# A decoder block: kernel rows, Toeplitz load, shifts and convolution in two channel halves, with the fourth chunk of keys and values between the two convolutions

## The chip, the core and the metric

The kernel runs on one core of a Trainium2 chip. A core has five engines with their own instruction queues: TensorE (PE) for matrix products, VectorE (DVE), ScalarE (ACT), GpSimd (POOL) and SyncE (SP), which here only issues DMAs. They wait for each other through semaphores. The metric is the device time of one execution in microseconds (us). A profile is one such execution, recorded instruction by instruction.

## The reference

One decoder layer for 16 sequences of 128 tokens with 128 channels. Three sublayers follow each other, each ended by a layer norm:

```python
# 1. state-space sublayer: layer norm over channels, then per channel d a linear recurrence over 64 states
xn = (x - mu) / jnp.sqrt(var + LN_EPS) * ln_gamma + ln_beta
dt = jnp.exp(log_dt)
dA = jnp.exp(-jnp.exp(log_A) * dt[:, None])
dB = B_param * dt[:, None]
def step(h, u):
    h = dA * h + dB * u[..., None]
    y = jnp.einsum('dn,bdn->bd', C_param, h) + D_param * u
    return (h, y)
# y over time, then  x + (y @ W_out.T + b_out)
x = _layernorm(x + attn(x))
# 2. cross attention: 16 heads of 8 channels; keys and values from ctx_1024
x = _layernorm(x + xattn(x, ctx, ctx, mask))
# 3. gated feed-forward, 128 -> 512 -> 128, with quantised weights and activations
x = _layernorm(x + ffn(x))
```

The recurrence is linear and does not depend on the data, so for each channel it equals a convolution over time with a kernel of 128 taps, k_d(t) = sum over n of C*dB*dA^t, plus D at t = 0.

## The kernel before, in words

The program is written by hand: every engine has one list of instructions in a fixed order, and every wait is written out. Nothing reorders the lists, so the order in the code is the order on each queue.

**Kernel rows.** ACT computes powers of the decay (lines 297 and 299). PE turns them into the taps by 128 small matmuls, one per channel (lines 746 to 750, tile PB[2]); f32 matmuls show as two records each. ACT copies the result to `KS` (line 329). Four DMAs, two from SP and two from ACT (`store_kernel`, line 160), write it to the DRAM buffer `kpad`, which has 31 zero rows ahead of the taps (line 183 writes them from `zrow`, counted by `kz_dma`). SP waits for all four stores (line 188) and then reads `kpad` back with overlapping rows into `Tz`, 2 MB, which gives a 32-wide Toeplitz block per channel (line 189).

**Input.** DVE takes the layer norm's statistics, POOL the reciprocal square roots, ACT and DVE the standardised input, which ends in `U[:, 0, d, b]` (signal `z_ready`). `U` has four slots of time shifted by 0, 32, 64 and 96 steps: DVE copies slot 1 in three pieces (line 542), ACT slots 2 and 3 in four pieces of half the channels each (`shift`, line 320), and POOL clears the rest (line 221).

**Keys and values.** The context is projected in four chunks of four sequences (lines 754 to 764), each a key matmul of 512 columns and four value matmuls. ACT copies each chunk out (`keys_evac`, line 307): chunks 0 and 1 as they are, with DVE making the four head-masked copies `KM` (line 549), and chunks 2 and 3 by four masked copies on ACT. Chunk c reuses the PSUM tiles of chunk c-2, so its matmuls wait for that chunk's copies (lines 757 and 758).

**Convolution.** PE waits for `wsum_ready` and for the third value copy, does one small product `ones x wsum` (line 769; `wsum` holds absolute sums of the feed-forward weights), then waits for the shifts, the cleared rows and `Tz` (lines 770 to 773) and runs 128 matmuls, one per channel, 256 records (lines 774 to 777). After that PE adds the output bias into four PSUM tiles (`out_bias`), and DVE turns the result by 32x32 transposes (`turn`, line 564), which the output projection (`out_weights`) reads. DVE's first residual (line 575) is the first instruction behind both.

**The rest** (attention over eight pairs of sequences, feed-forward) is not touched.

Of the kernel before, what the change touches and what calls it, by code (L numbers as in the profile page):

```python
# [5 lines left out]
B, T, D = 16, 128, 128  # L6
# [3 lines left out]
L, NL = 32, 4  # L10
# [7 lines left out]
def program(nc, xrev, xprm, ctxT, mask, rmask, heads_w, ssm, drow, rows, wfn, out):  # L18
# [10 lines left out]
    with ctx:  # L29
        def sb(name, shape, dt=f32):  # L30
            return ctx.enter_context(nc.sbuf_tensor(name, shape, dt))

        def sem(name):
            return ctx.enter_context(nc.semaphore(name))

        def sems(names):
            return [sem(n) for n in names.split()]

        kpad = nc.dram_tensor("kpad", [4, KROWS * 32], f32, kind="Internal").ap()

        neghalf = sb("neghalf", [128, B])
        ones = sb("ones", [128, 128])
        zrow = sb("zrow", [4, (L - 1) * 32])
# [14 lines left out]
        X2 = sb("X2", [128, B, D])  # L62
        P1 = X2[0:NS + 1, :, :]
        P2 = sb("P2", [NS + 1, 8, D])
        KS = sb("KS", [128, 16, 32])
        Tz = sb("Tz", [128, 4, L, 32])
        U = sb("U", [128, NL, D, B])
        yT = sb("yT", [128, B, NL, L])
        xp = sb("xp", [128, B, D])
# [16 lines left out]
        Eb = Tz[:, :, :, :].rearrange("p c r d -> p c (r d)")  # L86
        RD = sb("RD", [128, 32])

        free = U[:, :, :, :].rearrange("p i d b -> p (i d b)")
# [48 lines left out]
        kp_dma, tz_dma = sems("kp_dma tz_dma")  # L138
# [21 lines left out]
        def store_kernel(eng, c):  # L160

            eng.dma_start(kpad[c:c + 1, (L - 1) * 32:].rearrange("a (q n) -> (a q) n", q=8),
                          KS[32 * c:32 * c + 8, :, :].rearrange("q r d -> q (r d)")).then_inc(kp_dma, 16)

        block = ctx.enter_context(nc.Block())

# [1 line left out]
        @block.sync  # L168
        def _(sp):
            sp.dma_start(ss[:, :, :], ssm).then_inc(ld_ssm, 16)  # L170
            sp.dma_start(xin[:, 0:4, :], xrev[:, 0:4, :]).then_inc(ld_x[0], 16)
            sp.dma_start(cbd[NS:NS + 1, :], drow).then_inc(ld_ssm, 16)
            for i in range(1, 4):
                sp.dma_start(xin[:, 4 * i:4 * i + 4, :], xrev[:, 4 * i:4 * i + 4, :]).then_inc(ld_x[i], 16)
            sp.dma_start(rowsB[:, :, :].rearrange("p a d -> p (a d)"),
                         rows.to_broadcast([128, 3 * D])).then_inc(ld_rows, 16)
            sp.dma_start(Ws[:, :, :], heads_w).then_inc(ld_w, 16)
            sp.dma_start(rowmask[:, :], rmask).then_inc(ld_rmask, 16)
            for c in range(2):
# [3 lines left out]
            sp.dma_start(kpad[:, 0:(L - 1) * 32], zrow[:, :]).then_inc(kz_dma, 16)  # L183
            sp.wait_ge(ks_ready, 1)
            sp.wait_ge(kz_dma, 16)
            for c in range(2):
                store_kernel(sp, c)
            sp.wait_ge(kp_dma, 16 * 4)
            sp.dma_start(Tz[:, :, :, :].rearrange("p c r d -> p c (r d)"),
                         bass.AP(kpad.tensor, 0, [[32, 128], [KROWS * 32, 4], [1, L * 32]])).then_inc(tz_dma, 16)  # L190
            sp.dma_start(xp[:, :, :], xprm).then_inc(ld_xp, 16)
            sp.dma_start(mk8[:, :], mask).then_inc(ld_mask, 16)

            for n in range(PAIRS):
                sp.wait_ge(y_ready, 2 * n + 2)
# [94 lines left out]
        def _(act):  # L290
# [10 lines left out]
            def standardise(x, i, bs, terms, rs, nb, ready):  # L301
                act.wait_ge(terms, i + 1)
                for b in bs:
                    ins = a.activation(x[:, b, :], x[:, b, :], ACT.Identity, scale=rs[:, b:b + 1], bias=nb[:, b:b + 1])  # L304
                ins.then_inc(ready, 1)

            def keys_evac(c):
                act.wait_ge(k_proj, c + 1)
                keys = PB[c % 2][:, :].rearrange("p (b t) -> p b t", b=4)
                if c < 2:  # L310
                    a.activation(KT[:, 4 * c:4 * c + 4, :], keys, ACT.Copy).then_inc(k_ready, 1)
                else:
# [7 lines left out]
            def shift(half, i):  # L320

                act.wait_ge(z_ready, 4)
                s = slice(64 * half, 64 * half + 64)
                a.activation(U[0:T - L * i, i, s, :], U[L * i:T, 0, s, :], ACT.Copy).then_inc(u_act, 1)  # L324

            standardise(xin, 0, range(0, 4), nb0_ready, rs0, nb0, xhat_ready)
            standardise(xin, 1, range(4, 8), nb0_ready, rs0, nb0, xhat_ready)
            act.wait_ge(k_done, 1)
            a.activation(KS[0:104, :, :], PB[2][0:104, :].rearrange("p (r d) -> p r d", d=32), ACT.Copy).then_inc(ks_ready, 1)
            act.wait_ge(ks_ready, 1)  # L330
            act.wait_ge(kz_dma, 16)
            for c in range(2, 4):
                store_kernel(act, c)
            act.dma_start(Wf[:, :, :], wfn).then_inc(ld_f, 16)
            keys_evac(0)
            shift(0, 2)
            shift(0, 3)
            shift(1, 2)
            shift(1, 3)
            act.wait_ge(ld_rmask, 16)  # L340
            for c in range(1, 4):
                keys_evac(c)

            def x1T_evac(i):
                act.wait_ge(x1t_done, i + 1)
# [123 lines left out]
        def _(dve):  # L469
# [18 lines left out]
                ins.then_inc(signal, 1)  # L488


            v.memset(PB[2][:, :], 0.0).then_inc(pb_zero, 1)

            k = mark(v.memset(P1[NS:NS + 1, 1:16, :], 0.0))
            k = mark(v.memset(P1[NS:NS + 1, 0, :], 1.0))
# [241 lines left out]
        def _(pe):  # L736
            t = nc.tensor

            def mm(o, l, r, start=True, stop=True):
                return t.matmul(o, l, r, start=start, stop=stop)  # L740
# [1 line left out]

            pe.wait_ge(pow_ready, 24)
            pe.wait_ge(p2_ready, 1)
            pe.wait_ge(pb_zero, 1)
            for c in range(32):
                for j in range(4):
                    d = 32 * j + c
                    ins = mm(PB[2][32 * j:32 * j + 8, :].rearrange("p (r d) -> p r d", d=32)[:, :, c],
                             P2[:, :, d], P1[:, :, d])  # L750
            ins.then_inc(k_done, 1)

            pe.wait_ge(ld_w, 16)
            for c in range(4):
# [5 lines left out]
                if c == 1:  # L760
                    pe.wait_ge(ks_ready, 1)
                for b in range(4):
                    ins = mm(PB[3 - c % 2][:, 128 * b:128 * b + 128], ctxs[:, c, 128 * b:128 * b + 128], Wv)
                ins.then_inc(v_proj, 1)

            pe.wait_ge(wsum_ready, 1)
# [3 lines left out]
            pe.wait_ge(u_dve, 3)  # L770
            pe.wait_ge(u_act, 4)
            pe.wait_ge(u_zero, 4)
            pe.wait_ge(tz_dma, 16)
            for c in range(32):
                for j in range(4):
                    ins = mm(PA[32 * j:32 * j + 32, 64 * c:64 * c + 64].rearrange("p (b i) -> p i b", i=NL),
                             Tz[:, j, :, c], U[:, :, 32 * j + c, :])
            ins.then_inc(conv_done, 1)
            pe.wait_ge(k_ready, 4)
            pe.wait_ge(vc_ready, 4)  # L780
            pe.wait_ge(mw_ready, 1)
# [235 lines left out]
```

## Time and profile before

| | |
|---|---|
| median of 3 runs | 167.99 us (167.67 to 168.63) |
| the profiled execution's own time | 169.66 us |
| its span, first to last instruction | 167.9 us |
| busy: PE / DVE / ACT / POOL | 117.2 / 124.4 / 107.5 / 65.6 us |
| mean granted TensorE clock | 0.878 of full speed |

The span is 1.76 us shorter than the profiled execution's own time; what lies around it is start and end. No engine is busy all the time, so the time is set by a chain of waits. The stage that the change touches ends at about 40 us, with DVE's first residual.

### The profile page before, as it was taken

Reading aid. Unit: us, or ns where it says so; the run is one execution under the profiler, and the core shown is the slowest. Engines: PE = TensorE matmul, PEld = TensorE weight load, DVE = VectorE, ACT = ScalarE, POOL = GpSimd, SP = SyncE. Lnnn points to the kernel's source line nnn. Section 1 sums busy time; section 2 is a strip of 40 time slices with the busy share of each in tenths; the row PEclk is TensorE's granted clock in tenths of the full one; section 3 lists DMA queues with packets and bytes.
Section 4 is the critical chain, followed back from the end, with each engine's and each line's share of the span. In section 5 each row is a group of like instructions: output and inputs, shape, how many; then the busy total and the mean of one; then the engine's idle time right before and its main releaser. Section 6 shows DMA issues by size and latency. Waiting matters only on the chain.

```text
span 167.9 us, 4831 instructions
## 1 busy us (share of the span) xinstructions
PE 117.2 (70%) x1908; PEld 85.8 (51%) x1908; DVE 124.4 (74%) x375; ACT 107.5 (64%) x191; POOL 65.6 (39%) x103
## 2 busy tenths in 40 slices
PE   0026975998583888899999989867249866665540
PEld 0025654995451676676877767734027443334430
DVE  6699999825936334559889798796687999999831
ACT  3596399600466556587777856826758989997420
POOL 8389992001663001024344264042110555555552
PEclk9999998589879569999999999999855999998555
DMA  4880589300000000000000000000000000010000
GB/s 82 263 318 19 147 266 425 125 4 0 0 0 4 0 0 4 4 2 4 4 2 4 4 4 0 4 0 0 4 0 2 2 31 31 31 35 31 31 31 31
DMA packets 3583, 8.18 MB, mean 49 GB/s; under 512 B 645, under 2 KB 1798, under 8 KB 3434
## 3 DMA queue, kind: packets, MB, share of 16 engines
q1 hardware_dynamic: 3386, 7.07, 12.3%
q10 hardware_dynamic: 176, 0.82, 1.5%
q8 instruction: 15, 0.25, 0.5%
q14 instruction: 6, 0.05, 0.1%
HBM read 6.75 MB, written 1.13 MB: 47 GB/s over the span
## 4 chain that ended last, share of the span: by engine, by line
DVE 36%; PE 34%; ACT 18%; issue 4%; POOL 3%; DMA 2%; SPq 1%; DVEq 0%; POOLq 0%
PE PA L740 15%; PE PB L740 13%; ACT Tz L363 7%; DVE st L484 6%; DVE sm L683 5%; DVE U L675 5%; DVE U L696 3%; ACT x L304 2%; PE PB L943 2%; DMA cbd<-drow 2%; ACT U L324 2%; DVE mv L487 2%; DVE U L613 2%; DVE Tz L595 2%; ACT KM L314 1%
## 5 line engine op out<-in xcount | busy, mean ns | idle before, releaser
L363 ACT ACTIVATE Tz<-PA 128x2048 f32<-128x2048 f32 x16 | 30.1, 1879 | 15.6 <-PE PA L740 15.6
L595 DVE TENSOR_SCALAR Tz<-Tz 128x1024 f32<-128x1024 f32 x32 | 21.6, 698 | 12.1 <-ACT Tz L363 12.1
L740 PE MATMUL PA<-QT,KM 32*128 32x128 f32 x512 | 20.5, 300 | 3.6 <-ACT Tz L363 3.6
L740 PEld LDWEIGHTS PA<-QT,KM 32*128 32x128 f32 x512 | 17.4, 202 | 7.6 <-issue 7.6
L943 PE MATMUL PB<-Ws,U 128*128 128x128 f32 x64 | 12.0, 334 | 11.3 <-ACT U L434 11.2
L740 PE MATMUL PB<-Tz,vx 128*32 128x128 f32 x512 | 18.0, 281 | 1.2 <-DVE Tz L595 1.2
L249 POOL COPY vx<-Vc 128x128 f32<-128x128 f32 x16 | 8.6, 537 | 23.2 <-PE PB L740 22.5
L943 PEld LDWEIGHTS PB<-Ws,U 128*128 128x128 f32 x64 | 8.5, 166 | 14.6 <-ACT U L434 14.6
L304 ACT ACTIVATE x<-x,nb,rs 128x128 f32<-128x128 f32 x20 | 8.7, 514 | 10.8 <-POOL nb L262 10.8
L740 PEld LDWEIGHTS PB<-Tz,vx 128*32 128x32 f32 x512 | 13.3, 112 | 3.9 <-DVE Tz L595 1.7
L740 PE MATMUL PB<-x1T,Ws 128*128 128x256 f32 (+1 forms) x24 | 12.4, 604 | 3.6 <-ACT Vc L317 2.5
L265 POOL TENSOR_SCALAR ve<-mv 128x2 f32<-128x2 f32 x8 | 3.4, 428 | 27.2 <-DVE mv L487 27.2
L434 ACT ACTIVATE U<-U,sm 128x512 f32<-128x512 f32 x16 | 10.7, 714 | 4.5 <-DVE sm L689 4.5
L740 PE MATMUL PA<-Wt,xqT 128*128 128x512 bf16 x32 | 10.9, 439 | 3.4 <-DVE U L613 2.5
L740 PE MATMUL PB<-X,P 65*8 65x16 f32 x256 | 3.3, 223 | 13.0 <-ACT X L299 11.4
L284 POOL TENSOR_SCALAR U<-U,mv,rs 128x128 f32<-128x128 f32 x14 | 11.3, 804 | 1.4
L231 POOL TENSOR_SCALAR ve<-mv 128x4 f32<-128x4 f32 (+1 forms) x9 | 3.1, 350 | 21.9 <-DVE mv L487 21.6
L675 DVE TENSOR_TENSOR U<-U,PA 128x512 f32<-128x512 f32 x16 | 10.1, 669 | 2.0 <-ACT U L426 2.0
L426 ACT ACTIVATE U<-PA,cg 128x512 f32<-128x512 f32 x16 | 10.3, 682 | 1.7 <-PE PA L740 1.7
L441 ACT ACTIVATE hq<-PB 128x512 bf16<-128x512 f32 x16 | 9.5, 594 | 2.0 <-PE PB L943 2.0
L277 POOL TENSOR_SCALAR ve<-mv 128x2 f32<-128x2 f32 x8 | 1.8, 227 | 21.7 <-DVE mv L487 21.7
L683 DVE TENSOR_REDUCE sm<-U 128x2 f32<-128x1024 f32 x8 | 9.8, 1219 | 0.2
(107 smaller groups left out, 268.2 us busy)
## 6 DMA issues: line engine op xcount, KB each, us to landing
Tz<-kpad SPq DMA_DIRECT2D x1, 2048.0 KB, 10.8
x<-xrev SPq DMA_DIRECT2D x4, 256.0 KB, 4.1
x1T<-ctxT SPq DMA_DIRECT2D x2, 512.0 KB, 7.7
xp<-xprm SPq DMA_DIRECT2D x1, 1024.0 KB, 12.9
out<-U SPq DMA_DIRECT2D x8, 128.0 KB, 1.9
Wf<-wfn ACTq DMA_DIRECT2D x1, 768.0 KB, 4.8
Ws<-heads_w SPq DMA_DIRECT2D x1, 384.0 KB, 6.9
rowsB<-rows SPq DMA_DIRECT2D x1, 192.0 KB, 6.4
```

Source lines behind the costliest of these rows:

```text
L284: ins = g.tensor_scalar(yo[:, n % 2, bb, :], s3[:, n % 2, bb, :], mv3[:, n % 2, bb, 0:1], rs3[:, n % 2, bb:bb + 1], ALU.subtract, ALU.mult)
L304: ins = a.activation(x[:, b, :], x[:, b, :], ACT.Identity, scale=rs[:, b:b + 1], bias=nb[:, b:b + 1])
L363: a.activation(Eb[:, h:h + 2, :].rearrange("p u k -> p (u k)"), PA[:, :], ACT.Exp, scale=float(DH) ** -0.5).then_inc(exped, 1)
L426: a.activation(th[:, m % 2, :], PA[:, 1024 * (m % 2):1024 * (m % 2) + 512], ACT.Silu, scale=cg[:, m:m + 1]).then_inc(th_ready, 1)
L434: a.activation(hm[:, bb, :], hp[:, n % 2, bb, :], ACT.Copy, scale=sm[:, n % 2, 3, bb:bb + 1], bias=MAGIC).then_inc(hm_ready, 1)
L441: a.activation(hq[:, (m // 2) % 2, m % 2, :, :], PB[m % 2][:, :].rearrange("p (c t) -> p c t", c=4), ACT.Copy, bias=-MAGIC).then_inc(hq_re ...
L484: k = mark(v.bn_stats(st[:, b, :], x[:, b, :]))
L595: v.tensor_scalar(Eb[:, u % 4, :], Eb[:, u % 4, :], E50, EM50, ALU.min, ALU.max).then_inc(clipped, 1)
L675: v.tensor_tensor(hp[:, n % 2, bb, :], th[:, bb, :], PA[:, o + 512:o + 1024], ALU.mult).then_inc(h_ready, 1)
L683: need(mark(v.tensor_reduce(s[:, 0, :], hp[:, n % 2, :, :], AX.X, ALU.max, apply_absolute_value=True)))
L740: return t.matmul(o, l, r, start=start, stop=stop)
L943: ins = t.transpose(PB[m % 2][:, 128 * c:128 * c + 128], hm[:, m % 2, 128 * c:128 * c + 128], idt)
```

## The change

Channel d is 32j + c with j from 0 to 3 and c from 0 to 31. Half 0 is c below 16, half 1 the rest. Everything from the taps to the convolution is done per half: `KS`, `kpad` and `Tz` get a half index, `kpad` has 8 rows of 16-wide taps, the taps of half 1 go to PB[3], there are two copies to `KS`, eight stores of 8 KB, two loads of `Tz` of 1 MB each, six copies of slot 1 on DVE, and the four `shift` copies take a half each as before, now as four blocks of 256 elements. The convolution of half 0 stands on PE ahead of the fourth chunk of keys and values, that of half 1 behind it and behind the `wsum` product. On ACT the first `KS` copy comes between the two groups of standardised input, and the second chunk's copies come between the shifts of the two halves.

```diff
-        kpad = nc.dram_tensor("kpad", [4, KROWS * 32], f32, kind="Internal").ap()
+        kpad = nc.dram_tensor("kpad", [8, KROWS * 16], f32, kind="Internal").ap()
-        KS = sb("KS", [128, 16, 32])
-        Tz = sb("Tz", [128, 4, L, 32])
+        KS = sb("KS", [128, 2, 16, 16])
+        Tz = sb("Tz", [128, 2, 4, L, 16])
...
+        def channels(u, h):
+            return u.rearrange("p (j h c) b -> p j h (c b)", j=4, h=2)[:, :, h, :]
+        def store_kernel(eng, h, c):
+            eng.dma_start(kpad[4 * h + c:4 * h + c + 1, (L - 1) * 16:].rearrange("a (q n) -> (a q) n", q=8),
+                          KS[32 * c:32 * c + 8, h, :, :].rearrange("q r d -> q (r d)")).then_inc(kp_dma[h], 16)
...
 SP
-            sp.wait_ge(ks_ready, 1)
             sp.wait_ge(kz_dma, 16)
-            for c in range(2):
-                store_kernel(sp, c)
-            sp.wait_ge(kp_dma, 16 * 4)
-            sp.dma_start(Tz[:, :, :, :].rearrange("p c r d -> p c (r d)"),
-                         bass.AP(kpad.tensor, 0, [[32, 128], [KROWS * 32, 4], [1, L * 32]])).then_inc(tz_dma, 16)
+            for h in range(2):
+                sp.wait_ge(ks_ready, h + 1)
+                for c in range(4 if h == 0 else 2):
+                    store_kernel(sp, h, c)
+                sp.wait_ge(kp_dma[h], 16 * 4)
+                sp.dma_start(Tz[:, h, :, :, :].rearrange("p j r d -> p j (r d)"),
+                             bass.AP(kpad.tensor, 4 * h * KROWS * 16, [[16, 128], [KROWS * 16, 4], [1, L * 16]])
+                             ).then_inc(tz_dma[h], 16)
...
 DVE
-            for q in range(3):
-                v.tensor_copy(U[L * q:L * q + L, 1, :, :], U[L * q + L:L * q + 2 * L, 0, :, :]).then_inc(u_dve, 1)
+            for h in range(2):
+                for q in range(3):
+                    v.tensor_copy(channels(U[L * q:L * q + L, 1], h),
+                                  channels(U[L * q + L:L * q + 2 * L, 0], h)).then_inc(u_dve, 1)
-            dve.wait_ge(conv_done, 1)
+            dve.wait_ge(conv_done, 2)
...
 PE
+            def convolve(h):
+                pe.wait_ge(u_dve, 3 * h + 3)
+                pe.wait_ge(u_act, 2 * h + 2)
+                pe.wait_ge(tz_dma[h], 16)
+                for c in range(16 * h, 16 * h + 16):
+                    for j in range(4):
+                        ins = mm(PA[32 * j:32 * j + 32, 64 * c:64 * c + 64].rearrange("p (b i) -> p i b", i=NL),
+                                 Tz[:, h, j, :, c % 16], U[:, :, 32 * j + c, :])
+                ins.then_inc(conv_done, 1)
+            keys_values(0)
+            keys_values(1)
+            keys_values(2)
+            pe.wait_ge(u_zero, 4)
+            convolve(0)
+            keys_values(3)
             pe.wait_ge(wsum_ready, 1)
             pe.wait_ge(const_set, 3)
             pe.wait_ge(vc_ready, 3)
             mm(PB[3][:, 0:3], ones[:, :], wsum[:, :]).then_inc(wsum_done, 1)
+            convolve(1)
```

PE's queue from the taps to the convolution, before (`PB2<-X2,P2` are the tap matmuls, `x1T,Ws` and `Ws,x1T` a chunk's keys and values, `PA<-U,Tz` the convolution):

```order
L740 MATMUL PB2<-X2,P2 8x16 x128
L740 MATMUL PB0<-x1T,Ws 128x512
L740 MATMUL PB3<-Ws,x1T 128x128 x4
L740 MATMUL PB1<-x1T,Ws 128x512
L740 MATMUL PB2<-Ws,x1T 128x128 x4
L740 MATMUL PB0<-x1T,Ws 128x512
L740 MATMUL PB3<-Ws,x1T 128x128 x4
L740 MATMUL PB1<-x1T,Ws 128x512
L740 MATMUL PB2<-Ws,x1T 128x128 x4
L740 MATMUL PB3<-wsum,ones 128x3
L740 MATMUL PA<-U,Tz 32x4x16 x128
```

The same stretch of PE's queue in the changed kernel:

```order
L754 MATMUL PB2<-X2,P2 8x16 x64
L754 MATMUL PB3<-X2,P2 8x16 x64
L754 MATMUL PB0<-x1T,Ws 128x512
L754 MATMUL PB3<-Ws,x1T 128x128 x4
L754 MATMUL PB1<-x1T,Ws 128x512
L754 MATMUL PB2<-Ws,x1T 128x128 x4
L754 MATMUL PB0<-x1T,Ws 128x512
L754 MATMUL PB3<-Ws,x1T 128x128 x4
L754 MATMUL PA<-U,Tz 32x4x16 x64
L754 MATMUL PB1<-x1T,Ws 128x512
L754 MATMUL PB2<-Ws,x1T 128x128 x4
L754 MATMUL PB3<-wsum,ones 128x3
```

Half of the convolution has moved ahead of the fourth chunk; the other 64 matmuls follow the `wsum` product.

SP's queue from the zero rows on, before:

```order
L183 DMA kpad<-zrow 4x992
L162 DMA kpad<-KS 8x512 x2
L189 DMA Tz<-kpad 128x4x1024
L191 DMA xp<-xprm 128x2048
L192 DMA mk8<-mask 128x16
```

The same stretch of SP's queue in the changed kernel:

```order
L187 DMA kpad<-zrow 8x496
L166 DMA kpad<-KS 8x256 x4
L194 DMA Tz<-kpad 128x4x512
L166 DMA kpad<-KS 8x256 x2
L194 DMA Tz<-kpad 128x4x512
L197 DMA xp<-xprm 128x2048
L198 DMA mk8<-mask 128x16
```

SP stores all of the first half itself; its two stores of the second half, the second load and `xp` now stand behind the first load. ACT stores the other two of the second half.

## Rows read from the trace of the kernel before

**Rows 1.** The chain that ended last, 26 to 40 us: start us, us, what.
```profile
26.47 2.42 ACT KM L314 x4
...
29.53 0.56 PE PB L740 x2
30.08 6.62 PE PA L740 x240
36.70 3.24 PE PB L740 x12
39.96 0.43 DVE x L575
```

**Rows 2.** DMA issues of the page: destination<-source, KB, us from issue to landing.
```profile
Tz<-kpad SPq DMA_DIRECT2D x1, 2048.0 KB, 10.8
...
Wf<-wfn ACTq DMA_DIRECT2D x1, 768.0 KB, 4.8
```

**Rows 3.** Timeline of instructions, 11 to 34 us: start us, us, engine, line, operation.
```profile
11.43 2.75 PE L740 MATMUL PB<-X,P 65*8 65x16 f32 x223 [11.43 <-ACT X L299]
...
21.20 4.29 ACT L324 ACTIVATE U<-U 64x1024 f32<-64x1024 f32 x4 [0.56 <-DVE U L536]
...
22.22 1.02 PE L740 MATMUL PB<-x1T,Ws 128*128 128x512 f32 x2
...
23.08 1.05 PE L740 MATMUL PB<-Ws,x1T 128*128 128x128 f32 x8
...
32.23 0.96 DVE L560 TENSOR_SCALAR Wf<-Wf 128x1536 f32<-128x1536 f32 x1
```

**Rows 4.** Line 740 by stretch: us, PE busy (count), weight loads busy (count), PEclk, DMA share, GB/s.
```profile
24.20:26.50 2.30, 0.00 (x0) 0.00 (x0) 1.00 0.96 367
...
28.00:29.00 1.00, 1.00 (x6) 0.73 (x4) 0.50 1.09 455
```

**Rows 5.** Tile Tz by stretch: us, busy of PE, weight loads, DVE, ACT, PEclk.
```profile
31.00:32.00 1.00, 1.00 (x48) 1.00 (x44) 0.00 (x0) 0.00 (x0) 0.50 0.23 75
...
34.60:35.00 0.40, 0.40 (x30) 0.40 (x24) 0.00 (x0) 0.00 (x0) 0.77 0.00 0
35.00:36.00 1.00, 1.00 (x57) 1.00 (x53) 0.00 (x0) 0.00 (x0) 1.00 0.06 16
```

**Rows 6.** Two PSUM copies of ACT, groups by form: busy us, mean ns | idle before.
```profile
L355 ACT ACTIVATE QT<-PB 128x256 f32<-128x256 f32 x3 | 1.2, 384 | 2.8 <-PE PB L740 2.8
...
L329 ACT ACTIVATE KS<-PB 104x512 f32<-104x512 f32 x1 | 0.6, 597 | 1.4 <-PE PB L740 1.4
```

**Rows 7.** Waits of SP's queue: total us, times, longest us.
```profile
SPq L185 <- DMA kpad<-zrow: 6.2, 1, 6.2
...
SPq L189 <- DMA kpad<-KS: 1.5, 1, 1.5
```

**Rows 8.** Timeline of SP's issues.
```profile
6.99 0.33 SPq L183 DMA_DIRECT2D kpad<-zrow  x1
...
16.97 0.63 SPq L162 DMA_DIRECT2D kpad<-KS  x2
...
19.11 0.39 SPq L189 DMA_DIRECT2D Tz<-kpad  x1
```

**Rows 9.** DMA queues by packets, MB, share of 16 engines: 20.5-21, 21-22, 23-25, 26-27 us.
```profile
q10 hardware_dynamic: 31, 0.19, 95.8%
...
q1 hardware_dynamic: 14, 0.06, 25.9%
...
q1 hardware_dynamic: 136, 0.56, 93.0%
...
q1 hardware_dynamic: 101, 0.41, 101.2%
```

**Rows 10.** Lines 542 and 249: duration ns min/median/max, first and last start us.
```profile
L542 DVE COPY U<-U x3: 1217/1222/1948, 21.2 to 24.4; 32x2048 f32<-32x2048 f32 x3
...
L249 POOL COPY vx<-Vc x4: 296/746/1241, 23.3 to 26.2; 128x128 f32<-128x128 f32 x4
```

More of the change, by code:

```diff
@@ L37, in sems @@
             return [sem(n) for n in names.split()]
-        kpad = nc.dram_tensor("kpad", [4, KROWS * 32], f32, kind="Internal").ap()
+        kpad = nc.dram_tensor("kpad", [8, KROWS * 16], f32, kind="Internal").ap()
         neghalf = sb("neghalf", [128, B])
         ones = sb("ones", [128, 128])
-        zrow = sb("zrow", [4, (L - 1) * 32])
+        zrow = sb("zrow", [8, (L - 1) * 16])
         Ws = sb("Ws", [128, 6, 128])
@@ L85, in program @@
         vx = sb("vx", [128, 2, 2, H * 32 + 16])
-        Eb = Tz[:, :, :, :].rearrange("p c r d -> p c (r d)")
+        Eb = Tz[:, :, :, :, :].rearrange("p h j r d -> p (h j r d)").rearrange("p (u k) -> p u k", u=4)
         RD = sb("RD", [128, 32])
@@ L137, in program @@
         kz_dma = sem("kz_dma")
-        kp_dma, tz_dma = sems("kp_dma tz_dma")
+        kp_dma, tz_dma = [sem(f"kp_dma{h}") for h in range(2)], [sem(f"tz_dma{h}") for h in range(2)]
         var0, rstd0, nb0_ready, nb1_ready, xhat_ready, z_ready, u_dve, u_act, pb_zero = sems("var0 rstd0 nb0_ready nb1_ready xhat_ready z_ready u_dve u_act pb_zero")
@@ L182, in _ @@
             sp.wait_ge(const_set, 1)
-            sp.dma_start(kpad[:, 0:(L - 1) * 32], zrow[:, :]).then_inc(kz_dma, 16)
-            sp.wait_ge(ks_ready, 1)
+            sp.dma_start(kpad[:, 0:(L - 1) * 16], zrow[:, :]).then_inc(kz_dma, 16)
             sp.wait_ge(kz_dma, 16)
-            for c in range(2):
-                store_kernel(sp, c)
-            sp.wait_ge(kp_dma, 16 * 4)
-            sp.dma_start(Tz[:, :, :, :].rearrange("p c r d -> p c (r d)"),
-                         bass.AP(kpad.tensor, 0, [[32, 128], [KROWS * 32, 4], [1, L * 32]])).then_inc(tz_dma, 16)
+            for h in range(2):
[6 more added lines that the diff above has]
+                             ).then_inc(tz_dma[h], 16)
             sp.dma_start(xp[:, :, :], xprm).then_inc(ld_xp, 16)
@@ L318, in keys_evac, with shift, kernel_evac @@
                              ACT.Copy).then_inc(vc_ready, 1)
-            def shift(half, i):
+            def shift(h, i):
                 act.wait_ge(z_ready, 4)
-                s = slice(64 * half, 64 * half + 64)
-                a.activation(U[0:T - L * i, i, s, :], U[L * i:T, 0, s, :], ACT.Copy).then_inc(u_act, 1)
+                a.activation(channels(U[0:T - L * i, i], h), channels(U[L * i:T, 0], h), ACT.Copy).then_inc(u_act, 1)
+            def kernel_evac(h):
+                act.wait_ge(k_done, h + 1)
+                a.activation(KS[0:104, h, :, :], PB[2 + h][0:104, 0:256].rearrange("p (r d) -> p r d", d=16),
+                             ACT.Copy).then_inc(ks_ready, 1)
             standardise(xin, 0, range(0, 4), nb0_ready, rs0, nb0, xhat_ready)
+            kernel_evac(0)
             standardise(xin, 1, range(4, 8), nb0_ready, rs0, nb0, xhat_ready)
-            act.wait_ge(k_done, 1)
-            a.activation(KS[0:104, :, :], PB[2][0:104, :].rearrange("p (r d) -> p r d", d=32), ACT.Copy).then_inc(ks_ready, 1)
-            act.wait_ge(ks_ready, 1)
+            kernel_evac(1)
+            act.wait_ge(ks_ready, 2)
             act.wait_ge(kz_dma, 16)
             for c in range(2, 4):
-                store_kernel(act, c)
+                store_kernel(act, 1, c)
             act.dma_start(Wf[:, :, :], wfn).then_inc(ld_f, 16)
@@ L337, in _ @@
             shift(0, 3)
+            keys_evac(1)
             shift(1, 2)
@@ L340, in _ @@
             act.wait_ge(ld_rmask, 16)
-            for c in range(1, 4):
-                keys_evac(c)
+            keys_evac(2)
+            keys_evac(3)
             def x1T_evac(i):
@@ L488, in stats @@
                 ins.then_inc(signal, 1)
-            v.memset(PB[2][:, :], 0.0).then_inc(pb_zero, 1)
+            for h in range(2):
+                v.memset(PB[2 + h][:, 0:256], 0.0).then_inc(pb_zero, 1)
             k = mark(v.memset(P1[NS:NS + 1, 1:16, :], 0.0))
@@ L540, in _ @@
             dve.wait_ge(z_ready, 4)
-            for q in range(3):
-                v.tensor_copy(U[L * q:L * q + L, 1, :, :], U[L * q + L:L * q + 2 * L, 0, :, :]).then_inc(u_dve, 1)
+            for h in range(2):
+                for q in range(3):
+                    v.tensor_copy(channels(U[L * q:L * q + L, 1], h),
+                                  channels(U[L * q + L:L * q + 2 * L, 0], h)).then_inc(u_dve, 1)
             dve.wait_ge(ld_f, 16)
@@ L744, in _, with keys_values @@
             pe.wait_ge(p2_ready, 1)
[L745 to L751, printed above, removed]
+            pe.wait_ge(pb_zero, 2)
+            for h in range(2):
+                for c in range(16):
+                    for j in range(4):
+                        d = 32 * j + 16 * h + c
+                        ins = mm(PB[2 + h][32 * j:32 * j + 8, 0:256].rearrange("p (r d) -> p r d", d=16)[:, :, c],
+                                 P2[:, :, d], P1[:, :, d])
+                ins.then_inc(k_done, 1)
             pe.wait_ge(ld_w, 16)
-            for c in range(4):
+            def keys_values(c):
                 pe.wait_ge(ld_ctx[c // 2], 16)
@@ L759, in _ @@
                 mm(PB[c % 2][:, :], Wk, ctxs[:, c, :]).then_inc(k_proj, 1)
-                if c == 1:
-                    pe.wait_ge(ks_ready, 1)
+                if c == 0:
+                    pe.wait_ge(ks_ready, 2)
                 for b in range(4):
@@ L764, in _ @@
                 ins.then_inc(v_proj, 1)
+            def convolve(h):
[3 more added lines that the diff above has]
+                for c in range(16 * h, 16 * h + 16):
+                    for j in range(4):
+                        ins = mm(PA[32 * j:32 * j + 32, 64 * c:64 * c + 64].rearrange("p (b i) -> p i b", i=NL),
[7 more added lines that the diff above has]
+            keys_values(3)
             pe.wait_ge(wsum_ready, 1)
@@ L769, in _ @@
             mm(PB[3][:, 0:3], ones[:, :], wsum[:, :]).then_inc(wsum_done, 1)
[L770 to L778, printed above, removed]
+            convolve(1)
             pe.wait_ge(k_ready, 4)
```

3 lines of the change are left out of this document (removed).

## The prediction

> **What bounds the kernel now.** First the chain of waits [rows 1]: it says which work decides the stage. PE's `wsum` product starts at 29.53, the convolution runs from 30.08 to 36.70, then bias and the first output products lead to DVE's first residual at 39.96. Ahead of `wsum` stands ACT, with the masked key copies (2.42 us) of the third chunk, the value copy behind them, and ahead of both the four shifts, 21.20 to 25.49 [rows 3]. Second, the DMA issues: the chain does not show that a second condition falls at the same moment. `Tz` is issued at 19.11 [rows 8] and lands 10.8 us later [rows 2], at 29.9. So the convolution has two gates, ACT's work (30.08) and the load (29.9), and taking away one alone gains nothing. Third, PE's stretches: from 24.13 (23.08 + 1.05 [rows 3]) PE has nothing, and 24.20 to 26.50 is empty [rows 4]. That is the room for half a convolution. Fourth, the clock: after that hole PE runs at 0.50 of full speed, the 1.2 GHz level, from 28 on [rows 4], and through the convolution until about 34.7 [rows 5].
>
> **Convolution, the term that gains.** 256 records take 6.62 us [rows 1]. A 1 us stretch at half clock counts 48, one at full clock 57 [rows 5], a ratio of 0.84. With 4.65 us at half clock (30.08 to about 34.73) and the rest at full, 256 = x(4.65 * 0.84 + 1.97), so x = 43.6 a us: 128 records take 2.95 us at full clock, 3.5 at half. I take 3.2 for the second half. The first half fits the hole: shifts of half 0 end about 1.07 * 2 after 21.20, DVE's three copies by about 24.3 (below), PE is free at 24.13. Conv 0 then ends near 27.3, the fourth chunk (1.02 + 1.05, overlapped, about 1.9, from [rows 3]) near 29.2, still before ACT wants its keys at about 29.3 (26.47 + 2.42 + the value copy). If the load of half 0 holds conv 0 back by more than about one us, that cover begins to go.
>
> **ACT's gate.** The same copies stand ahead of the third value copy as before, two shifts and the second chunk having changed places. The one `KS` copy of 597 ns becomes two, each about the 384 ns of a 256-column copy [rows 6]. The first of these delays the second group of standardised input by at most 0.38 and so `z_ready`; DVE is mostly behind ACT there, so I take 0.15 (0 to 0.38). Hence `wsum` ends at 30.25 and conv 1 starts no earlier.
>
> **The load's gate.** This is the uncertain term, and it is one serial chain on SP's queue.
> - The zero rows, queued behind the context loads, were issued at 6.99 and waited for 6.2 us after the issue [rows 7, 8]: SP is free at 13.5. The taps of half 0 are done by 11.43 + 2.75 * 128/223 = 13.0 [rows 3], their copy by about 13.5.
> - Four stores at 0.63/2 each [rows 8] end at 14.8; the wait for stores lasted 1.5 after SP's own two [rows 7], so load 0 is issued at about 16.1.
> - First data: after the issue at 19.11 SP's queue moved nothing up to 21.0 and 14 packets in 21 to 22 [rows 9], so 2.0 us of latency: 18.1.
> - A packet of 4 KB took 0.93 * 2 * 16/136 = 219 ns at 23 to 25, and 1.012 * 16/101 = 160 at 26 to 27 [rows 9]. No row has 2 KB packets of this buffer. Half of these is 80 to 110 ns; if the time goes by the packet and not by the byte, 160 to 219; less than 80 would need engines faster than any row here. I take 100, nearer to the slow end of the byte reading, because each load runs through its own early phase, which was the slow one. An engine has 32 packets: 3.2 us.
> - `Wf`, now beside load 0, has 128 packets of 6 KB at 0.958 * 0.5 * 16/31 = 247 ns [rows 9], 8 an engine, 2.0 us. The last engine trails: 512 packets at the mean of 219 and 160 from 21.4, plus 0.7 of `Wf` left, end at 28.2 against 29.9 seen, 1.7 for 2 MB, so 0.85 for 1 MB. Load 0 lands at 18.1 + 3.2 + 2.0 + 0.85 = 24.15.
> - SP's two stores of half 1 stand behind it on the queue. That a small store waits for bulk ahead of it is what the zero rows showed. With 0.6 for them, load 1 is issued at 24.75 and lands at 24.75 + 2.0 + 3.2 + 0.85 = 30.8. With 80 ns it is 29.5 and does not bind; with 110, 31.4.
>
> So conv 1 starts at 30.8, 0.55 behind ACT's gate, and ends at 34.0 instead of 36.70: 2.7 us earlier.
>
> The Trainium skill, page "DMA: Bandwidth & Descriptors", section "Anatomy of one DMA", puts a DMA at about 2.0 us plus its bytes at 436 GB/s, fitted on GpSimd's queue. By it each 1 MB load takes an estimated 4.4 us and conv 1 would start at ACT's gate, which is the first rival below. The trace disagrees for this buffer: 6.8 by the formula, 10.8 measured [rows 2].
>
> **Behind it.** Bias and first output products take the same 3.24 us on PE [rows 1], so the first residual moves with conv 1, to 37.25. DVE hides behind this: it was free at 33.19 (32.23 + 0.96 [rows 3]). Six copies of about 1217/2 + 80 ns replace three, plus 0.25 in all. One of the old three took 1948 against 1217, and POOL's copies 296 to 1241 in the same stretch [rows 10], so the two engines delay each other; in the worst case all four POOL copies, 3.0 us, fall between DVE's. DVE is then late by 0.25 to 3.25. Its two transposes (1.3 us before the residual) must start by about 35.9, so up to 2.7 is hidden, and the worst case costs 0.55. I take DVE 1 us late, at nothing. The page "SBUF — State Buffer" of the Trainium skill, section "SBUF: two separate sides", says why: such a copy and a GpSimd instruction share a port pair by an exclusive lock for the whole instruction. By it more, shorter copies mean more handovers; the 0.55 is the most it would add here.
>
> ACT's last value copy, which the bias waits for, ends near 32.4 and is hidden by conv 1. `xp` stands behind load 1 as it stood behind the one load; 64 KB an engine at 160 ns per 4 KB is 2.6 us more, about 33.4, and the residual needs it at 37. Different strides of weights (`Tz`) and of PSUM writes have no row; their counts and sizes are the same, so I cost them at nothing, with 0.2 either way. The rest of the program hangs on this stage's end and moves as a whole.
>
> Sum: -6.62 + 3.2 for the convolution on the path, + 0.17 for ACT's slip, + 0.55 for the load = -2.7. Against the profiled execution, 169.66 (span 167.9 and 1.76 around it), that is 166.96. The median of the runs was 167.99, 1.67 below that execution, so the forecast there is **165.3**. On its own it spans 164.3 to 166.4 (packets of 90 to 115 ns, conv 1 at either clock).
>
> **Rivals.**
> - The load does not bind (packets of 80 ns, or less latency). Conv 1 starts at 30.25 at full clock, since PE has fewer holes: ends at 33.2, -3.5, **164.5**. For it: the rate at 26 to 27. Against: the slow first 4 us of the old load.
> - The clock falls before conv 1. PE still has a hole, from 29.2 to 30.8 with only `wsum` in it, and after the hole of 2.4 us the clock fell. Conv 1 takes 3.5, and the bias, until the clock is back, costs some half of its 2.7 us more: +1.7 on the forecast, **167.0**. Against: half of the convolution now fills the old hole.
> - Slower: packets cost their time each, not by the byte. The chain is 18.1 + 2.0 + 0.85 + 0.6 + 2.0 + 0.85 = 24.4 plus 64 packets. Conv 1 must start by 33.5 to break even, so the point is 142 ns. At 160 load 1 lands at 34.6 and the time is **169.1**; at 219 it lands at 38.4, 172.9. For it: 1024 packets move what 512 did, from the same few rows. Against: the old time fell from 219 to 160 with the same packet size, so size alone does not set it.
> - The change does not do what it says: load 0 is late, conv 0 stands in front of the fourth chunk and holds it. Also PE's taps stopped for 1.5 us after record 223; if that stop fell within half 0, everything on SP moves by 1.5. With load 0 near 27 and load 1 near 33.5 nothing is left of the gain: **168**.
>
> **Chances.** Forecast 0.42, free load 0.22, clock 0.13, packets 0.13, blocked chunk 0.10. A measurement of this kernel tells about 0.5%, 0.84 us, from no change: faster is below 167.15, slower above 168.83. Faster: 0.42 + 0.22 + 0.07 of the clock case + 0.05 of the blocked one = 0.76; slower: 0.10 of the packets' and 0.02 of the blocked chunk's; the rest, 0.12, same. The range goes from 163.4 (free load, and a better clock in the scores behind) to 168.6; outside are most of the packet case and little below.
>
> **What would show it.** In the changed profile: conv 0 starts at 24 to 25, right behind the third chunk; load 0 is issued near 16 and lands near 24; load 1 is issued within a us of that and lands at 29.5 to 31.5; conv 1 starts when it lands, not before 30.2, and takes about 3 us; the bias follows without a wait; the first residual is at 36.5 to 38. PEclk stays at full speed between 25 and 30. I am wrong if load 1 lands after 33, if PE stands at conv 0 beyond 26, or if DVE's transposes start after 36.

## The result and the profile after

The changed kernel took 163.63 us in the median of four runs (163.2 to 166.37), the kernel before 167.83 in the runs beside it. The ratio is 0.9728, 95% interval 0.9668 to 0.9788: faster by 2.7%. Times the median of before this is 163.3 us, 2 us below the forecast and just below the low end of the range, 163.4. Two repeats gave 0.9775 and 0.9827, so the gain is there each time, at 1.7 to 2.7%. Ratios leave out executions over 1.5% above the fastest of their kernel, on either side, as the first profiled one of the changed kernel (166.37 us, with TensorE at half clock from 31 us on), so a ratio can differ from that of the medians. The rows "after" below are from a repeat of the same kernel (span 162.4 us, own time 164.16), and that first execution comes back further down.

The chain that ended last in the changed kernel, 25 to 35 us (start us, us, what), answers to [rows 1]:

```profile
25.46 2.42 ACT KM L320 x4
27.89 0.49 ACT Vc L323
28.38 0.14 issue
28.52 0.35 PE PB L754 x2
28.87 2.51 PE PA L754 x118
31.38 3.24 PE PB L754 x12
34.62 0.02 issue
34.64 0.43 DVE x L589
```

The chain has the same members as before and still begins with ACT's key copies; no DMA stands in it. The convolution on it takes 2.51 us and not 6.62, the bias and first output products the same 3.24.

Executions differ before the stage begins, too, so the stage is measured from ACT's first shift to the first residual. Before that was 21.20 to 39.96, 18.8 us [rows 1, 3]. The timeline of the changed kernel (start us, us, engine, line, operation) answers to [rows 3] and [rows 8]:

```profile
15.54 0.40 SPq L194 DMA_DIRECT2D Tz<-kpad  x1
16.61 0.59 ACTq L344 DMA_DIRECT2D Wf<-wfn  x1
20.15 2.13 ACT L329 ACTIVATE U<-U 64x1024 f32<-64x1024 f32 x2 [0.57 <-DVE U L548]
20.78 0.39 SPq L194 DMA_DIRECT2D Tz<-kpad  x1
23.10 2.33 PE L754 MATMUL PA<-U,Tz 128*32 128x64 f32 x128 [0.44 <-DVE U L555]
28.80 2.58 PE L754 MATMUL PA<-U,Tz 128*32 128x64 f32 x128
```

From 20.15 to 34.64 it is 14.5 us: the stage is 4.3 us shorter, and the medians differ by 4.2. The rest of the program moved as a whole: from the first residual to the end of the span it is 127.8 us, before 127.9. The first half of the convolution stands at 23.10, held by DVE's copies and not by its load; the second follows the `wsum` product at once.

The DMA issues (KB, us from issue to landing) answer to [rows 2]; the two loads took 5.0 and 6.9 us, of which the row gives the median:

```profile
Tz<-kpad SPq DMA_DIRECT2D x2, 1024.0 KB, 6.0
...
Wf<-wfn ACTq DMA_DIRECT2D x1, 768.0 KB, 6.6
```

Load 0 had landed at 20.5 and load 1 at 27.7, 1.2 us ahead of the second convolution.

### The profile page after: what moved, and what is told of

Its sections match the earlier page's. It is cut to its first block, busy times and chain, and to the rows that moved or that the text cites. A ratio compares the mean times of both kernels' runs of the same rounds, so it can differ in the third digit from the quotient of the medians.

```text
span 164.6 us, 4839 instructions
## 1 busy us (share of the span) xinstructions
PE 113.5 (69%) x1905; PEld 82.5 (50%) x1908; DVE 124.8 (76%) x379; ACT 107.5 (65%) x192; POOL 64.2 (39%) x103
## 4 chain that ended last, share of the span: by engine, by line
DVE 37%; PE 33%; ACT 17%; issue 5%; POOL 3%; DMA 2%; SPq 1%; DVEq 0%; POOLq 0%
PE PB L754 15%; PE PA L754 12%; ACT Tz L374 7%; DVE st L495 6%; DVE sm L697 5%; DVE U L689 5%; DVE U L710 3%; ACT U L329 2%; DVE mv L498 2%; PE PB L966 2%; DMA cbd<-drow 2%; DVE U L627 2%; DVE Tz L609 2%; ACT x L310 1%; ACT KM L320 1%
## 5 line engine op out<-in xcount | busy, mean ns | idle before, releaser
L754 PE MATMUL PA<-QT,KM 32*128 32x128 f32 x512 | 19.9, 294 | 3.2 <-ACT Tz L374 3.2
L754 PEld LDWEIGHTS PA<-QT,KM 32*128 32x128 f32 x512 | 16.8, 195 | 7.4 <-issue 7.4
L966 PE MATMUL PB<-Ws,U 128*128 128x128 f32 x64 | 10.8, 304 | 12.9 <-ACT U L445 12.9
L966 PEld LDWEIGHTS PB<-Ws,U 128*128 128x128 f32 x64 | 7.4, 151 | 16.2 <-ACT U L445 16.2
L271 POOL TENSOR_SCALAR ve<-mv 128x2 f32<-128x2 f32 x8 | 3.4, 427 | 27.2 <-DVE mv L498 27.2
L754 PE MATMUL PA<-Wt,xqT 128*128 128x512 bf16 x29 | 9.4, 414 | 3.9 <-DVE U L627 2.5
```

Of the source, the lines that this page charges most:

```text
L966: ins = t.transpose(PB[m % 2][:, 128 * c:128 * c + 128], hm[:, m % 2, 128 * c:128 * c + 128], idt)
```

## The experiments

After the result there were three theories for the two microseconds more than forecast. (1) The load does not bind, since SP's and ACT's transfers are served in the order of their issue and `Wf` had been counted twice. (2) The new layout of `Tz` makes each record of the convolution cheaper. (3) The clock alone: the filled hole keeps TensorE at 2.4 GHz. Rivals to the whole were that the split alone gives the gain, and that only the moved half matters.

**The changed kernel again.** Two repeats without an edit, beside other runs of the kernel before.

> The changed kernel once more, for a second profile, since the first one had TensorE at half clock from 31.0 to 37.6 us and the time of its other runs was about 3 us lower. Theory A (half of the convolution left the path, and TensorE no longer drops to half clock ahead of the bias): about 163.4 us, convolution 1 from 29.6 to about 32.6, the eight bias records in about 2.8 us where the first profile had 4.7, first residual near 36.5 to 37. Theory B (the clock falls in every execution and the gain comes from the attention and feed-forward behind): bias again 4.7 us, first residual near 39.

> The changed kernel a third time, beside the others on one chip. About 163.7 us; first residual 15 us after z_ready where the clock stays at full speed between 30 and 35, 18 where it falls.

Measured: 163.79 us, ratio 0.9775 [0.9698, 0.9851], and 164.19, 0.9827 [0.9777, 0.9877]. The stage took 14.5 us in both; in the first profiled execution it had been 18.3. Its chain shows where those 3.8 us went:

```profile
29.65 1.01 PE PA L754 x43
30.66 1.04 issue
31.70 2.37 PE PA L754 x79
34.08 5.10 PE PB L754 x12
39.18 0.02 issue
39.20 0.43 DVE x L589
```

PE stopped for 1.04 us within the second convolution with nothing to wait for that the profile shows; then the rest ran at a granted clock of 0.50 (31 to 32, 33 to 34), and the bias took 5.10 instead of 3.24 at a mean of 0.63. That is the rival "the clock falls", in one of the three executions of this kernel that were profiled. In the other two the clock stayed at 1.00 from 20 to 39.7.

**Split, but nothing moved ahead.** Both convolutions behind the fourth chunk and the `wsum` product.

```diff
             keys_values(2)
-            pe.wait_ge(u_zero, 4)
-            convolve(0)
             keys_values(3)
 ...
             mm(PB[3][:, 0:3], ones[:, :], wsum[:, :]).then_inc(wsum_done, 1)
+            pe.wait_ge(u_zero, 4)
+            convolve(0)
             convolve(1)
```

> Rows, loads, shifts and convolution in halves as in the changed kernel, but both convolutions behind the fourth chunk and the wsum product, where the one convolution stood before. Theory A (filling the hole pays): the gain goes; wsum at about 29.4, convolution 29.6 to 36, 167 to 168 us. Theory B (earlier and finer loads and copies pay by themselves): stays within 0.5 of 163.4.

Measured: 166.75 us, ratio 0.9999 [0.9955, 1.0044]. In the total the split alone is worth nothing that can be told; what pays there is the half in PE's hole. In the one profile, though, the stage is 17.7 us against 18.8 before: the convolution took 5.77 us and not 6.64, and the `wsum` product ran at full clock. The 18.8 are from the one profile before, of an execution of 169.66 us where the others took 167.67 to 168.63, so its stage may be a long one. Tile `Tz` by stretch (us; busy and records of PE, weight loads, DVE, ACT; clock; DMA) shows the layout's rate at either level:

```profile
30.00:31.00 1.00, 1.00 (x49) 1.00 (x44) 0.00 (x0) 0.00 (x0) 0.50 0.00 0
31.00:32.00 1.00, 1.00 (x48) 1.00 (x44) 0.00 (x0) 0.00 (x0) 0.50 0.00 0
32.00:33.00 1.00, 1.00 (x69) 1.00 (x63) 0.00 (x0) 0.00 (x0) 0.92 0.00 0
33.00:34.00 1.00, 1.00 (x73) 1.00 (x67) 0.00 (x0) 0.00 (x0) 1.00 0.09 16
```

At half clock the new layout counts 48 as the old one did [rows 5]; at full clock 73 against the old 57 [rows 5]. A record counts in every stretch that it reaches into, so the rates are lower: by the starts of the records 37.5 a us in both layouts at half clock, and at full clock 55 (128 in 2.33 us) against 43 (256 in 5.93 us, the next run). So there is more than the clock, but only at full clock.

**The hole filled in the kernel before.** Five idle matmuls of 256 columns keep PE busy there.

```diff
+                if c == 3:
+                    for f in range(5):
+                        mm(PA[:, 256 * f:256 * f + 256], Wk, ctxs[:, 0, 0:256])
```

> The kernel before with five idle matmuls of 256 columns (about 2.1 us at full clock) in TensorE's hole ahead of the fourth chunk; they write PSUM that the convolution overwrites, nothing else is changed. Theory A with the clock as a second part of the gain: TensorE stays at full clock through the convolution, 256 records in about 5.9 instead of 6.6 us, 0.7 to 1.5 us faster than before, 166.3 to 167.1 us. Rival (only the moved work counts, the clock nothing): 167.8, no change. Rival (the clock is the whole gain): about 163.5.

Measured: 167.21 us, ratio 0.9984 [0.9922, 1.0046]. The convolution now ran at full clock throughout and took 5.93 us instead of 6.62, the stage 17.9 instead of 18.8. In the total 0.9 us of 168 stays within the interval. Theory 3 alone fails: by these two profiles the clock gives 0.9 of the 4.3 us. Half of 5.93 is 2.97, which is the prediction's 2.95 for 128 records at full clock; the changed kernel needs 2.33.

**Four steps of weights in one convolution.** The kernel with the filled hole again, with the weights read at steps of 64, 32, 16 and 1 elements; the right taps are left out.

```diff
+            flat = Tz[:, :, :, :].rearrange("p c r d -> p (c r d)")
...
+                step = (64, 32, 16, 1)[c // 8]
+                    base = 512 * j + c
-                             Tz[:, j, :, c], U[:, :, 32 * j + c, :])
+                             flat[:, base:base + 31 * step + 1:step], U[:, :, 32 * j + c, :])
```

> The kernel before with its hole on PE filled, so that the convolution runs at full clock, and with the convolution's weights read from Tz at four different steps: 64 elements (256 bytes) for channels c 0 to 7, 32 (128 bytes, the step of the kernel before) for 8 to 15, 16 (64 bytes, the step of the changed kernel) for 16 to 23, and 1 for 24 to 31; 64 records each. This leaves the right taps out, so the output is not the reference's; the work is the same in count and size. Theory (the step between weight elements in SBUF sets the rate at full clock): at 32 the section takes 64/43 = 1.5 us, at 16 it takes 64/55 = 1.17 us, at 64 it is at least 1.5, at 1 at most 1.17. Rival (the new layout's gain came from something else, as the order of channels, the PSUM tile or the neighbours): all four sections take the same time, about 1.5 us.

Measured: one run, 170.19 us, with the convolution at full clock from 30.16 to 36.14. By the starts of their first records the sections took 2.00, 1.41, 1.50 and 1.07 us; the third has a stop at 34.3 in it and is about 1.2 without. Weight loads of tile `Tz`, taken in a stretch inside each of the four sections (ns min/median/max, first and last start us):

```profile
L740 PEld LDWEIGHTS PA<-U,Tz x56: 195/251/316, 30.2 to 31.9; 128*32 128x32 f32 x56
```

```profile
L740 PEld LDWEIGHTS PA<-U,Tz x57: 170/203/230, 32.2 to 33.4; 128*32 128x32 f32 x57
```

```profile
L740 PEld LDWEIGHTS PA<-U,Tz x34: 133/152/170, 33.6 to 34.2; 128*32 128x32 f32 x34
```

```profile
L740 PEld LDWEIGHTS PA<-U,Tz x60: 110/110/148, 35.0 to 35.8; 128*32 128x32 f32 x60
```

The median falls from 251 through 203 and 152 to 110 ns, with the step alone. The same two middle values stand in the real layouts, the whole convolution with the old `Tz` at full clock (the filled hole) and with the new one:

```profile
L740 PEld LDWEIGHTS PA<-U,Tz x256: 152/203/230, 28.5 to 34.2; 128*32 128x32 f32 x128
```

```profile
L754 PEld LDWEIGHTS PA<-U,Tz x256: 132/153/177, 23.1 to 31.1; 128*32 128x32 f32 x128
```

The rival, four equal sections, falls, and theory 2 stands: 32 weights a partition that lie 64 bytes apart load faster than 32 that lie 128 bytes apart. The Trainium skill, page "TensorE: Matmul & The Clock Gate", section "LDWEIGHTS (loading the stationary operand)", has a weight load's time follow from the count of columns alone. The trace disagrees for these f32 weights: 32 columns took 110 to 251 ns by their step.

**Late rows.** SP waits for the taps of both halves before its first store.

```diff
             sp.wait_ge(kz_dma, 16)
+            sp.wait_ge(ks_ready, 2)
             for h in range(2):
```

> The changed kernel, but SP waits for both halves' kernel rows before it stores the first; loads, order and copies as in the changed kernel. Load 0 is then issued some 2 us later (near 18.5 to 19 instead of 15.4 to 16.7). Theory A (both loads had 2 to 3 us of slack against their convolution, so the early half of the rows is not what pays): load 0 lands near 24, load 1 near 28 to 29, time within 1 us of the changed kernel, 163.4 to 164.8. Rival (as the prediction had it, the load chain is the tight term): conv 1 waits for load 1, 165.5 or more.

Measured: 167.1 us in the median of six runs between 164.0 and 168.16, the stage 17.1 us in the profiled one. The first reading, that load 0 has so much slack that its rows need not be early, fell. The timeline shows both convolutions late, and the order of the issues is turned round: `Wf` at 17.99, load 0 at 19.49.

```profile
17.99 0.59 ACTq L345 DMA_DIRECT2D Wf<-wfn  x1
19.49 0.40 SPq L195 DMA_DIRECT2D Tz<-kpad  x1
...
26.51 3.62 PE L755 MATMUL PA<-U,Tz 128*32 128x64 f32 x128 [2.84 <-DVE U L556]
26.76 0.39 SPq L195 DMA_DIRECT2D Tz<-kpad  x1
...
32.90 2.33 PE L755 MATMUL PA<-U,Tz 128*32 128x64 f32 x128 [0.69 <-DMA Tz<-kpad]
```

The 2.84 us ahead of the first convolution are put down to DVE, the releaser that the profile found last; load 1's issue at 26.76, behind stores that wait for load 0, says that it was the load. The second convolution is named as waiting for its load in plain words. The first also ran at half clock (3.62 us).

**Late rows, with `Wf` issued early.** The same wait, and ACT issues `Wf` ahead of its second `KS` copy.

```diff
             standardise(xin, 1, range(4, 8), nb0_ready, rs0, nb0, xhat_ready)
+            act.dma_start(Wf[:, :, :], wfn).then_inc(ld_f, 16)
             kernel_evac(1)
...
-            act.dma_start(Wf[:, :, :], wfn).then_inc(ld_f, 16)
```

> The changed kernel with SP waiting for the taps of both halves before its first store (as in the run with late rows), but with ACT issuing Wf ahead of its second KS copy, near 15, so that Wf is through before load 0 is issued near 19.4. Theory (the late rows cost because load 0 then stands behind Wf, not because 3 us of lead are needed): load 0 lands near 24, conv 0 starts near 24.2, load 1 lands near 29, conv 1 is not held by it; from z_ready to the first residual 14.5 to 15.5 us, and about 164.5 us in all. Rival (the early rows pay by themselves): load 0 lands near 26, conv 0 waits 2 us or more, from z_ready to the first residual stays near 17 us, and 167 in all.

Measured: 164.68 us, ratio 0.9884 [0.9804, 0.9964], the stage 14.5 us. `Wf` was issued at 11.77, load 0 at 17.80, and the loads took 5.1 us in the median:

```profile
17.80 0.39 SPq L195 DMA_DIRECT2D Tz<-kpad  x1
...
22.48 0.39 SPq L195 DMA_DIRECT2D Tz<-kpad  x1
...
22.80 2.34 PE L755 MATMUL PA<-U,Tz 128*32 128x64 f32 x128
```

The rows are late, and nothing is lost in the stage. So what the late rows had cost was load 0's place behind `Wf`, as the theory said; the rival (early rows pay by themselves, stage near 17) fell.

**What is left in the stage.** Three edits to gain more, or to see what the remaining holes cost: three idle matmuls between the fourth chunk and the `wsum` product; the `wsum` product behind the second convolution; and that with each bias product waiting for its own PSUM tile alone and DVE's rounding of `Wf` put behind its third residual.

```diff
             keys_values(3)
+            for f in range(3):
+                mm(PA[:, 1024 + 256 * f:1280 + 256 * f], Wk, ctxs[:, 0, 0:256])
```

```diff
+            convolve(1)
             pe.wait_ge(wsum_ready, 1)
...
-            convolve(1)
```

```diff
-            for i in range(4):
-                out_bias(i)
+            pe.wait_ge(k_ready, 3)
+            out_bias(0)
+            pe.wait_ge(mw_ready, 1)
+            out_bias(3)
+            pe.wait_ge(k_ready, 4)
+            out_bias(1)
+            pe.wait_ge(vc_ready, 4)
+            out_bias(2)
```

> The changed kernel with three idle matmuls of 256 columns (about 1.3 us) in the hole that is left between the fourth chunk and the wsum product. Theory A: in executions where the clock would have fallen at 31 it stays up, so the slowest runs go (166 us no longer seen) and the median is 163.0 to 163.4. Rival (the clock at that place does not depend on this hole): times and spread as in the changed kernel.

> The changed kernel with the wsum product behind convolution 1 instead of ahead of it; nothing else is changed. Theory A (in the changed kernel convolution 1 stands only behind ACT's third value copy, through the wsum product; its own conditions, shifts and load 1, are met by 27): convolution 1 follows the fourth chunk at about 27.9 and ends near 30.3, the bias then waits for ACT's last value copy near 32, so about 0 to 0.5 us faster than the changed kernel where its clock stays up. Rival (load 1 or the shifts gate convolution 1): it still starts at 29.6 or later and nothing changes.

> As e7, and the four bias products each wait only for the PSUM tile that they write (order 0, 3, 1, 2), and VectorE rounds the feed-forward weights behind its third residual instead of ahead of its first transpose. Theory A: bias from 30.7 to about 33.2, transposes from 31, first residual 2 us earlier against z_ready than in the changed kernel with the clock up (about 13 instead of 15.0 us), 161 to 162 us. Rival (the stage's end is no longer what the rest waits for): no faster than the changed kernel.

Measured: 163.77, ratio 0.9768 [0.9688, 0.9847], stage 14.9; 166.37, 0.9855 [0.9787, 0.9923], 15.3; 163.52, 0.9733 [0.9655, 0.981], 14.6. Each was expected to gain, and none can be told apart from the changed kernel as a gain; the second has the longest median of them, and the first still had an execution of 166.91 us. The chain of the second shows why an earlier start did not help:

```profile
27.20 1.06 PE PA L754 x48
28.26 1.15 issue
29.41 1.50 PE PA L754 x69
30.91 0.33 PE PB L754 x2
...
31.66 1.29 DVE Wf L572 x3
32.98 0.04 DVE Wf L574
33.02 0.84 issue
33.85 0.72 DVE yT L579
```

The second convolution begins at 27.2 instead of 28.9, but PE stops for 1.15 us in the middle with no releaser, and DVE's rounding of `Wf`, now late, stands in front of the transposes. In the third the stop was 1.22 us, in the first 0.31. The profile names no wait for these stops, but they have a common place and a common forerunner. They come 49 records into the second half when it stands behind the `wsum` product, 52 when it does not, and 43 with six idle records ahead of it, which is one place in PE's list; the tap matmuls stop after record 223 in every profile. And PE goes on 2.2 to 2.9 us after a 16 KB packet of a queue of the kind `instruction` has begun: 27.19 and 29.41 us in the second of these runs, 13.35 and 15.72 at the taps before. In the changed kernel, 27 to 28 us:

```profile
q8 instruction: 1, 0.02, 5.8%
```

It began at 27.47, and PE stopped at that place for 0.2 us, until 29.83; in the other repeat PE passed it 2.5 us behind the packet without a stop. The sooner the second half starts after that packet, the longer the stop: 1.15 and 1.22 us at a start 0.1 us ahead of it, 1.04 at 0.2 us behind it, 0.3 at 1.1, 0.2 at 1.3, none at 1.7. So PE seems to wait there for its next instructions, and most of what an earlier start gains is lost to that wait. No run here moved the packet: this is inferred, not shown.

## Why the prediction was right or wrong

**Right: the structure of the stage.** Two gates at the same moment [rows 1, 2], the hole on PE [rows 4], and half a convolution in it: the first half begins at 23.10 behind DVE's copies, the fourth chunk at 25.4, and ACT's keys are not held up. The run with the split alone (1.00) shows that in the total the move is what pays. Bias and output products stayed at 3.24, and DVE's six copies stayed hidden: the residual waits for PE. The first `KS` copy held nobody up, where 0.15 was taken: ACT's second group of standardised input ended at 13.81, while DVE was at the first until 14.2. From the first shift to the `wsum` product it was 8.37 us, before 8.33.

**Wrong: the load's gate.** Second convolution at 30.8, behind its load, was the forecast; it started on ACT's gate, and load 1 had landed 1.2 us before. The terms that failed are the step "First data", with its "2.0 us of latency", and the next but one, which has `Wf` "now beside load 0" for another 2.0 us. Both came from one wrong reading of [rows 9]: that SP's queue moved nothing up to 21.0 behind the issue at 19.11 was taken as latency, but the row of 20.5 to 21 has `Wf`'s queue holding the engines at 95.8%. `Wf` was thus counted twice, once hidden in the latency and once as sharing. In the changed kernel load 0 is issued first. Its queues (packets, MB, share of 16 engines) at 16.5 to 17, 18 to 19, 19 to 20 and 20 to 21 us, q1 with SP's transfers and q10 with ACT's:

```profile
q1 hardware_dynamic: 25, 0.05, 71.1%
```

```profile
q1 hardware_dynamic: 197, 0.40, 105.0%
```

```profile
q1 hardware_dynamic: 173, 0.28, 75.2%
q10 hardware_dynamic: 27, 0.08, 30.9%
```

```profile
q10 hardware_dynamic: 54, 0.33, 87.1%
q1 hardware_dynamic: 5, 0.01, 1.7%
```

Data begins at 16.6, 1.0 us behind the issue. From 18 to 19 only load 0 moves, though `Wf` was issued at 16.61; `Wf` comes when load 0 is through. A packet took 1.05 * 16/197 = 85 ns there, so 32 an engine are 2.7 us; with the slower first part all but the last few had gone 3.2 us after the first, and 0.7 later, at 20.5, the load had landed. So load 0 takes 1.0 + 3.2 + 0.7, where the prediction had 2.0 + 3.2 + 2.0 + 0.85. `Wf` runs between the two loads, 19.7 to 22, and hardly delays load 1 either: issued at 20.78, it has data 1.0 us later. It lands after 6.9 us (6.05 predicted) because of its end, which the prediction put at 0.85: 491 of its 512 packets had begun by 25.0, and the last one ended at 27.3, when 8 KB packets of `xp` had been running since 24.55. The waits of SP's queue (us in total, times, longest) answer to [rows 7]: the stores of the second half were held behind load 0, as predicted.

```profile
SPq L194 <- DMA kpad<-KS: 5.8, 2, 4.1
...
SPq L166 <- DMA kpad<-zrow: 0.2, 1, 0.2
```

The zero rows and the taps, the prediction's first step, came within 0.2 us of each other, and load 0 was issued 4.6 us ahead of the first shift (20.15 - 15.54), against 5.1 in the forecast (21.20 - 16.1). The Trainium skill, page "DMA: Bandwidth & Descriptors", section "Queues, rings and completion order", has each engine take turns between the queues it has work for, a whole packet at a time. These rows do not show turns between the two bulk transfers: `Wf` had nothing for some 3 us while load 0 ran, and only small packets of ACT's stores came in between. Whether the engines had `Wf`'s work at hand by then, or took a load's whole share as one turn, no row shows. With late rows the order was the other way round: from 20 to 21 us `Wf`'s queue had the engines to itself, and load 0, issued at 19.49, had its first data near 21.5:

```profile
q10 hardware_dynamic: 60, 0.37, 97.5%
```

**Wrong in size: the second convolution.** 3.2 us was taken (2.95 to 3.5), and 2.51 seen. The failed term is the different strides of weights and PSUM writes, "so I cost them at nothing, with 0.2 either way". There was no row for it, and the bound was an assertion: it was worth 0.6 us for each half at full clock (2.95 to 2.33). The rest of the miss of 0.7 is the clock, full instead of the mean of both levels (0.25), less the stop of 0.2.

**The clock.** Taken as a mean of both levels, it was full in two of three profiled executions and fell in one, at a price of about 2 us on the bias alone. What decides between them stays open: there the clock fell behind PE's stop of 1.04 us, but in the two runs with stops of 1.15 and 1.22 us it stayed at 1.00. In the kernel before, removing the fall gave 0.9 us in the stage.

The sum again, with what the stage shows:

| on the path | predicted | seen |
|---|---|---|
| convolution | -6.62 + 3.2 | -6.62 + 2.51 |
| ACT's gate | +0.17 | +0.04 |
| `wsum` product, 0.56 to 0.35 at full clock | 0 | -0.21 |
| load 1 | +0.55 | 0 |
| sum | -2.7 | -4.28 |

167.99 less 4.28 is 163.7; measured 163.63. That they agree so closely is in part luck: the three comparisons of this kernel give 4.6, 3.8 and 2.9 us, and the sum is from one execution on each side. The rival "the load does not bind" was the true case, at 164.5 and a chance of 0.22; with the weights' step it would have been 163.9. Packets by count, and a blocked fourth chunk, did not occur in the changed kernel. The blocked case did in the run with late rows: first convolution at 26.5, 167.1 us, against 168 worked out for it.

## What to carry to other kernels

When a transfer shows no data after its issue, look at what the other queues moved in that stretch before calling it latency; a big transfer that is not urgent goes behind the urgent one, or well ahead of it. A layout that halves a chunk also halves the step at which its weights are read: give such a step a row of its own by a small probe, or a wide bound. And move work into a hole on the waiting engine rather than fill it: the move gave 3.2 us in the stage (17.7 to 14.5; some 1.1 of it the clock, as both halves took 5.77 us and twice 2.33 is 4.66), the filling 0.9.

## What the runs showed of the hardware

- An f32 weight load of 32 columns at full clock took 251, 203, 152 and 110 ns at steps of 256, 128, 64 and 4 bytes in SBUF. At half clock the rate of records was the same at 128 and 64 bytes, 37.5 a us.
- Two queues' bulk transfers were served one after the other in the order of issue: `Wf` had no data for some 3 us behind a 1 MB load, and with `Wf` ahead a load's first data came about 2.0 us behind its issue instead of 1.0. Small stores did get in between: 16 packets of ACT's queue from 17 to 18 us.
- A 2 KB packet of the overlapping re-read took 85 ns, where 4 KB took 160 to 219 [rows 9]: by the byte.
- PE stopped for up to 1.2 us inside a run of equal matmuls, with no releaser, at one place of its list, and went on 2.2 to 2.5 us after a 16 KB `instruction` packet had begun (29.41 and 27.19).
